# Weight matrices loaded in quarters instead of halves, instruction orders laid out anew, one subtraction per row tile moved from VectorE to GpSimd

## The edit

Each of the six halves of Wk, Wq and Wv is loaded as two quarters of 512 rows by 512 columns, twelve in all. Two are issued at the start, and each further one is issued when the one two places ahead has landed; each is a job of its own in GpSimd's order. A unit of PE waits for both quarters of its half. The in-place subtraction `finish` (128x1024 float32, once for each of the first 12 row tiles) runs on GpSimd. The durations, latencies, landing times and priorities of the model are new, so the orders of all engines are laid out anew.

```diff
@@ -187,30 +187,34 @@
         return unit_us(u) * (c1 - c0) / slots(u)
     if kind in ("qk", "pv"):
         s = key if kind == "qk" else key[0]
-        return (0.43 if kind == "pv" and key[1] == 2 else 0.22) * step_us(s)
+        return (0.431 if kind == "pv" and key[1] == 2 else 0.2155) * step_us(s)
     if kind == "exp":
-        return 0.22 + 0.855 * step_us(key)
+        return 0.16 + 0.854 * step_us(key)
     if kind == "mask":
-        return 0.55 * len(STEPS[key][1])
...
-LAG = {"pe": 0.36, "dve": 0.18, "act": 0.14, "pool": 0.15, "sp": 0.2}
+LAG = {"pe": 0.37, "dve": 0.3, "act": 0.26, "pool": 0.17, "sp": 0.2}
...
-WEIGHTS = {"K": [22.0, 62.0], "Q": [38.0, 72.0], "V": [49.0, 82.0]}
+WEIGHTS = {("wk", 0, 0): 14.0, ("wk", 0, 1): 22.0, ("wq", 0, 0): 31.0, ("wq", 0, 1): 40.0,
+           ("wv", 0, 0): 45.0, ("wv", 0, 1): 50.0, ("wk", 1, 0): 57.0, ("wk", 1, 1): 64.0,
+           ("wq", 1, 0): 69.0, ("wq", 1, 1): 74.0, ("wv", 1, 0): 79.0, ("wv", 1, 1): 84.0}
+LOADS = list(WEIGHTS)
...
-                    job("dve", "finish", s, ("final", s))
+                    job("pool", "finish", s, ("final", s))
...
-    job("pool", "weights", 1, ("weight", ("K", 0)))
-    job("pool", "weights", 2, ("weight", ("Q", 0)))
+    for i in range(2, 12):
+        job("pool", "load", i, ("weight", LOADS[i - 2]), ("load", i - 1) if i > 2 else None)
...
-            job("pool", "mask", s, ("exp", s), ("weights", 2), ("mask", s - 1) if s and masked(s - 1) else None)
+            job("pool", "mask", s, ("exp", s), ("load", 5), ("mask", s - 1) if s and masked(s - 1) else None)
...
-URGENT = {"ycopy": 5.6, "evict": 3.0, "exp": -0.1, "mask": 7.3, "bound": 5.3, "cmax": 3.5, "croot": 11.1,
-          "negc": -3.5, "zrow": 2.7, "zinv": 2.0, "zout": 5.7, "zback": 4.9, "rstd": -4.9, "final": -0.8,
-          "fadd": -6.5, "store": -5.7, "zstat": -0.3, "x1": -3.0, "resid": 13.6, "stats": -1.1, "weights": 9.5,
-          "turn": -9.2, "x1root": -6.5, "ln3": -4.0, "finish": 5.7, "zroot": -7.0, "zadd": 1.4, "xstat": 4.9,
-          "ones": -4.2, "square": 0.0, "feature": 3.4, "fstat": -0.5, "apply": 1.9, "ynorm": -2.0,
-          "froot": -10.7, "norm": 1.0, "token": 0.9}
-PACE = [1.153, 1.022, 1.024, 0.993]
-IDLE = [-0.08, 0.01, 0.05, 0.14]
+URGENT = {"ycopy": 1.7, "evict": 5.7, "exp": -1.5, "mask": 5.6, "bound": 8.9, "cmax": 6.5, "croot": 12.9,
+          "negc": -7.0, "zrow": 0.5, "zinv": 2.2, "zout": 12.6, "zback": 4.5, "rstd": -3.8, "final": -15.4,
+          "fadd": -7.0, "store": -11.5, "zstat": -4.5, "x1": -4.3, "resid": 20.8, "stats": -1.1,
+          "weights": 9.5, "turn": 7.3, "x1root": -6.5, "ln3": -2.3, "finish": 4.6, "zroot": -5.8, "zadd": -1.6,
+          "xstat": 8.7, "ones": -8.0, "square": -0.6, "feature": 4.7, "fstat": 10.7, "apply": 2.7,
+          "ynorm": -0.6, "froot": -8.4, "norm": 1.0, "token": -3.7, "load": -6.4}
+PACE = [0.967, 1.057, 1.016, 1.006]
+IDLE = [-0.12, 0.01, 0.01, 0.08]
...
-        x = max([landed[a] - (jobs[a][2] if a[0] == k[0] != "unit" and a in jobs else 0.0) for a in after], default=0.0)
+        x = max([landed[a] - (jobs[a][2] if a[0] == k[0] and a[0] not in ("unit", "pv") and a in jobs else 0.2 if
+                              a in jobs and jobs[a][0] == engine == "dve" else 0.0) for a in after], default=0.0)
...
         def weights_ready(u):
 
-            if u[0] in "KQ" and u[1] == 0 and u[2] % 4 == 0:
-                PE.wait_ge(s_w["wk" if u[0] == "K" else "wq", u[2] // 4], 16)
-            if u[0] == "V" and u[1:3] == (0, 0):
-                PE.wait_ge(s_w["wv", u[3]], 16)
+            for r in range(2):
+                if u[0] in "KQ" and u[1] == 0 and u[2] % 4 == 0:
+                    PE.wait_ge(s_w["wk" if u[0] == "K" else "wq", u[2] // 4, r], 16)
+                if u[0] == "V" and u[1:3] == (0, 0):
+                    PE.wait_ge(s_w["wv", u[3], r], 16)
...
-        def finish(s):
-            x = xr[s % 4]
-            V.wait_ge(s_fin, 2 * s + 2)
-            V.tensor_scalar(out=x[:], in0=x[:], scalar1=sml[:, s % 4, 1:2], scalar2=None,
-                            op0=ALU.subtract).then_inc(s_done, 1)
 
...
-        def load(name, dst, src, h):
-            G.dma_start(out=dst[:, :, 512 * h:512 * h + 512],
-                        in_=src[:, 512 * h:512 * h + 512].rearrange("(c p) f -> p c f", p=128)
-                        ).then_inc(s_w[name, h], 16)
+        def load(i):
+            name, h, r = LOADS[i]
+            dst, src = {"wk": (wkb, wk_d), "wq": (wqb, wq_d), "wv": (wvb, wv_d)}[name]
+            if i >= 2:
+                G.wait_ge(s_w[LOADS[i - 2]], 16)
+            G.dma_start(out=dst[:, 4 * r:4 * r + 4, 512 * h:512 * h + 512],
+                        in_=src[512 * r:512 * r + 512, 512 * h:512 * h + 512].rearrange("(c p) f -> p c f", p=128)
+                        ).then_inc(s_w[name, h, r], 16)
...
+        def finish(s):
+            x = xr[s % 4]
+            G.wait_ge(s_fin, 2 * s + 2)
+            G.tensor_scalar(out=x[:], in0=x[:], scalar1=sml[:, s % 4, 1:2], scalar2=None,
+                            op0=ALU.subtract).then_inc(s_done, 1)
+
         def mask(s):
             k, parts = STEPS[s]
+            if s == 0:
+                G.wait_ge(s_mk, 16)
             G.wait_ge(s_exp, s + 1)
...
-            elif kind == "weights" and key == 0:
-                G.memset(half[:], -0.5).then_inc(s_half, 1)
-                load("wk", wkb, wk_d, 0)
-                load("wq", wqb, wq_d, 0)
-                G.dma_start(out=mk[:].rearrange("p j f -> p (j f)"), in_=mk_d).then_inc(s_mk, 16)
-            elif kind == "weights" and key == 1:
-                G.wait_ge(s_w["wk", 0], 16)
-                load("wv", wvb, wv_d, 0)
-                load("wk", wkb, wk_d, 1)
-                G.wait_ge(s_half, 1)
-            elif kind == "weights":
-                G.wait_ge(s_w["wq", 0], 16)
-                load("wq", wqb, wq_d, 1)
-                load("wv", wvb, wv_d, 1)
-                G.wait_ge(s_mk, 16)
+            elif kind == "finish":
+                finish(key)
+            elif kind == "load":
+                if key == 0:
+                    G.memset(half[:], -0.5).then_inc(s_half, 1)
+                    G.wait_ge(s_half, 1)
+                load(key)
+                if key == 4:
+                    G.dma_start(out=mk[:].rearrange("p j f -> p (j f)"), in_=mk_d).then_inc(s_mk, 16)
             elif kind == "mask":
                 mask(key)
...
```

More of the change, by code:

```diff
@@ L189, in job_us @@
         s = key if kind == "qk" else key[0]
-        return (0.43 if kind == "pv" and key[1] == 2 else 0.22) * step_us(s)
+        return (0.431 if kind == "pv" and key[1] == 2 else 0.2155) * step_us(s)
     if kind == "exp":
-        return 0.22 + 0.855 * step_us(key)
+        return 0.16 + 0.854 * step_us(key)
     if kind == "mask":
-        return 0.55 * len(STEPS[key][1])
+        return 0.47 * len(STEPS[key][1])
     if kind == "evict":
-        return {"V": 0.7, "K": 0.6, "Q": 0.72}[key[0]]
+        return {"V": 0.61, "K": 0.5, "Q": 0.6}[key[0]]
@@ L197, in job_us @@
     if kind == "square":
-        return 0.97 if key[1] == "K" else 1.22
+        return 0.88 if key[1] == "K" else 1.13
     if kind == "norm":
[L200 to L205, removed]
+        return 0.48 if key[1] == "K" else 0.6
@@ new lines, in job_us @@
+    return {"turnin": 0.45, "stats": 1.51, "apply": 0.74, "rstd": 0.92 if kind == "rstd" and key >= 10 else 0.6,
+            "feature": 1.25 if kind == "feature" and key >= 10 else 0.93, "token": 0.4,
+            "bound": 0.8, "cmax": 0.16, "croot": 0.55, "negc": 0.2, "ycopy": 1.14, "zrow": 0.5, "zinv": 0.15,
+            "zout": 0.35, "zback": 0.5, "ynorm": 0.61, "zadd": 0.6, "zstat": 1.51, "zroot": 0.9, "x1": 1.27, "xstat": 1.51,
+            "x1root": 0.9, "ln3": 0.74, "turn": 1.25, "fadd": 0.6, "fstat": 1.51, "froot": 0.9, "final": 1.34,
+            "finish": 1.8, "store": 0.4, "resid": 0.4, "ones": 0.2, "load": 0.6}[kind]
@@ L234, in jobs_of @@
         if i >= 10:
-            job("sp", "token", i, ("apply", i - 3 if i >= 13 else i % 3), ("weight", ("V", 0)) if i == 10 else None)
+            job("sp", "token", i, ("apply", i - 3 if i >= 13 else i % 3), ("weight", ("wv", 0, 1)) if i == 10 else None)
         job("dve", "stats", i, ("token", i), ("apply", i - 2) if i >= 2 else None)
@@ L270, in jobs_of @@
                     if v[1] == 0 and v[2] % 4 == 0:
-                        after.append(("weight", ("K", v[2] // 4)))
+                        after.append(("weight", ("wk", v[2] // 4, 1)))
                 elif v[0] == "Q":
@@ L274, in jobs_of @@
                     if v[1] == 0 and v[2] % 4 == 0:
-                        after.append(("weight", ("Q", v[2] // 4)))
+                        after.append(("weight", ("wq", v[2] // 4, 1)))
                 elif v[0] == "V":
@@ L278, in jobs_of @@
                     if v[1:3] == (0, 0):
-                        after.append(("weight", ("V", v[3])))
+                        after.append(("weight", ("wv", v[3], 1)))
```

(26 more changed lines are left out.)

## What the kernel has to compute

```python
def reference(x, Wq, bq, Wk, bk, Wv, bv, Wp, bp, W, b, logits, u):
    h = _layernorm(x)
    q, k, v = heads(h @ Wq + bq), heads(h @ Wk + bk), heads(h @ Wv + bv)
    att = jnp.einsum('bhtd,bhsd->bhts', q, k) * (1.0 / math.sqrt(D))
    # causal, and every fourth key column is masked out
    att = jnp.where(mask == 0, -jnp.inf, att)
    y = jnp.einsum('bhts,bhsd->bhtd', softmax(att), v)
    x = x + _layernorm(y @ Wp + bp)
    idx = jnp.argmax(log_softmax(logits) - jnp.log(-jnp.log(u)))   # one of 8
    return x + _layernorm(_layernorm(x) @ W[idx] + b[idx])
```

## Where the time went without the edit

| | before |
|---|---|
| median of 3 | 782.27 us (781.10 to 785.45) |
| profiled execution | 780.96 us, span 779.8 us |
| spans of the cores | 763.3 to 779.8 us |
| PE busy | 674.5 us (86%) |
| ScalarE (ACT) busy | 504.3 us (65%) |
| VectorE (DVE) busy | 443.3 us (57%) |
| GpSimd (POOL) busy | 211.9 us (27%) |
| longest part of the chain that ended last | PE, 62% of the span |

### One profiled run, no edit

How to read it: one execution, slowest core, us unless ns; L and a number is a source line. 1 busy time by engine, 2 the same in 40 slices (tenths; PEclk the granted TensorE clock), 3 DMA queues, 4 the chain that set the end, 5 groups by cost and what they waited for, 6 DMA issues and landing times.

```text
span 779.8 us, 17454 instructions; the slowest of 8 cores (763.3 to 779.8 us)
## 1 busy us (share of the span) xinstructions
PE 674.5 (86%) x5691; PEld 354.0 (45%) x5691; DVE 443.3 (57%) x744; ACT 504.3 (65%) x568; POOL 211.9 (27%) x363
## 2 busy tenths in 40 slices
PE   1761699999989989999999989899999999879956
PEld 1420244445555445555555544444545545334422
DVE  5622428798777444434243323377677767567586
ACT  3430243423558777778888876798888888558236
POOL 0000303453535132102111142231333234661200
PEclk9995799999999999999999999999999999889979
DMA  9979508975653030020700034433222222212324
GB/s 204 183 106 162 112 14 170 209 191 149 151 113 108 16 96 16 29 56 16 123 16 16 16 59 78 164 43 82 68 84 83 83 71 81 83 57 66 107 71 135
DMA packets 81125, 71.88 MB, mean 92 GB/s; under 512 B 60432, under 2 KB 66832, under 8 KB 81040
## 3 DMA queue, kind: packets, MB, share of 16 engines
q1 hardware_dynamic: 71936, 59.36, 29.4%
q0 software_dynamic: 8736, 11.14, 9.5%
q10 hardware_dynamic: 368, 0.27, 0.1%
HBM read 60.66 MB, written 8.52 MB: 89 GB/s over the span
## 4 chain that ended last, share of the span: by engine, by line
PE 62%; issue 15%; DVE 7%; DMA 6%; POOL 4%; ACT 4%; SPq 1%; another core or an unknown queue 0%; DVEq 0%; POOLq 0%; ACTq 0%
PE pj L853 21%; PE yab L973 20%; PE sps L921 8%; PE pj L898 7%; ACT Pr L1404 3%; DMA zr<-yev 2%; POOL Pr L1536 2%; DMA xin<-xq 2%; PE sps L923 1%; DVE yev L1166 1%; DMA zb<-zscr 1%; SPq L1648 1%; PE sps L1023 1%; PE sps L985 1%; PE pj L1023 1%
## 5 line engine op out<-in xcount | busy, mean ns | idle before, releaser
L1404 ACT ACTIVATE Pr<-sps,negc 128x1024 bf16<-128x1024 f32 (+1 forms) x416 | 431.3, 1080 | 131.8 <-PE sps L923 112.7
L973 PE MATMUL yab<-Pr,Vsb 64*65 64x512 bf16 (+3 forms) x1900 | 279.9, 347 | 15.2 <-DVE yev L1166 5.8
L973 PEld LDWEIGHTS yab<-Pr,Vsb 64*65 64x65 bf16 x1900 | 118.6, 107 | 129.4 <-issue 91.0
L1536 POOL TENSOR_TENSOR Pr<-Pr,mk_sb 128x172 bf16<-128x172 bf16 x192 | 110.3, 592 | 225.3 <-ACT Pr L1404 224.5
L921 PE MATMUL sps<-QY,Ksb 64*128 64x512 bf16 (+2 forms) x480 | 154.4, 343 | 3.1 <-ACT QY L1386 0.9
L923 PE MATMUL sps<-QY,Ksb 64*128 64x512 bf16 (+2 forms) x480 | 154.9, 344 | 0.0
L1176 DVE TENSOR_TENSOR QY<-yev,zb 64x512 bf16<-64x512 f32 x64 | 47.3, 740 | 56.3 <-DMA zb<-zscr 55.3
L921 PEld LDWEIGHTS sps<-QY,Ksb 64*128 64x128 bf16 x480 | 44.6, 94 | 43.5 <-issue 18.4
L853 PE MATMUL pj<-wpb,QY 64*128 64x512 bf16 x384 | 57.6, 389 | 6.6 <-DVE ff L1231 5.6
L1166 DVE COPY yev<-yab 65x1024 f32<-65x1024 f32 x32 | 39.0, 1218 | 26.5 <-PE yab L973 26.2
L1078 DVE TENSOR_TENSOR Vsb<-pj,bvb 128x512 bf16<-128x512 f32 x48 | 31.7, 685 | 30.0 <-PE pj L853 25.1
(11 more groups left out here) (176 smaller groups left out, 844.2 us busy)
## 6 DMA issues: line engine op xcount, KB each, us to landing
xin<-xkv SPq DMA_DIRECT2D x21, 512.0 KB, 4.4
xr<-xq SPq DMA_DIRECT2D x16, 512.0 KB, 3.5
zb<-zscr SPq DMA_DIRECT2D x31, 256.0 KB
xin<-xq SPq DMA_DIRECT2D x12, 512.0 KB, 4.9
out<-xr SPq DMA_DIRECT2D x12, 512.0 KB, 2.7
wkb<-wk POOLq DMA_DIRECT2D x2, 1024.0 KB, 17.9
wqb<-wq POOLq DMA_DIRECT2D x2, 1024.0 KB, 14.7
wvb<-wv POOLq DMA_DIRECT2D x2, 1024.0 KB, 11.9
```

Of the source, the lines that this page charges most:

```text
L973: mm = PE.matmul(yab[0:65, 512 * hd + n0:512 * hd + n0 + w], Vsb[64 * row:64 * row + 64, c, 65 * h:65 * h + 65], Pr[64 * row:64 * row + 64 ...
L1404: A.activation(out=Pr[:, s % 4, :, 0:wide], in_=sps[s % 2][:, :, 0:wide], func=AF.Exp, bias=negc[:, k:k + 1], scale=0.125).then_inc(s_exp, 1)
L1536: op = G.tensor_tensor(out=view, in0=view, in1=mk[:, j:j + 1, :].broadcast_to([128, 2, BAND]), op=ALU.mult)
```

## Measured

Run time stayed within half a per cent, down by 0.48%.

| | before | after |
|---|---|---|
| median of 20 | 783.73 us (780.43 to 787.93) | 781.43 us (773.96 to 845.74) |
| ratio to before | | 0.9952, 95% interval 0.9928 to 0.9975 |
| profiled execution | 780.96 us, span 779.8 us | 780.5 us, span 778.9 us |
| spans of the cores | 763.3 to 779.8 us | 762.5 to 778.9 us |
| VectorE / GpSimd busy | 443.3 / 211.9 us | 434.8 / 233.3 us |

The highest time after is of an execution in which one die ran at a lower clock; the ratio leaves such ones out. The kernel became faster by 0.5%, some 4 us by the ratio (the medians of all executions differ by 2.3 us). The prediction had 770.6 us, 12 less than before.

The account below looks back on a forecast made before the run. PE was taken to be held at the start by GpSimd's weight issues, and over 0.9 busy in most later stretches. 782.3 - 16.2 (start) + 4 (given back) + 0.5 (subtraction and orders) = 770.6 us, range 763 to 780.

Parts of the forecast that it names:

- What held PE at the start: Start of the kernel: GpSimd standing in weight-half issues delays a LayerNorm root, VectorE and PE; quarters can take away 16.2 us.
- What of that lasts: After the start: busy DMA engines let second weight halves land only somewhat earlier, so 4 us of 16.2 is given back.
- The moved subtraction: Last subtraction, twelve times: 9.4 us off VectorE, 12 x about 2.1 us onto GpSimd, idle late; counted even.
- The new orders: Orders of the engines: 0.5 us lost in all, to GpSimd's idle time taken by the subtraction and to new orders.
- The strongest way to slower: GpSimd's order: quarter waits ahead of roots keep the idle, subtractions delay output-tile roots by 5 us: 787 us; slower 0.08.

## Looking back

### Why the prediction failed

**What held PE at the start: right.** The prediction said that GpSimd, stuck in issuing half-matrix loads, kept VectorE and so PE waiting, and that 16.2 us could be had there. In the kernel after the 17.25 us and 14.56 us waits are gone, and the first exponential starts 18 us earlier. With the quarter loads alone, all other orders untouched, the kernel took 765.98 us, ratio 0.9796: 16.0 us of 783.

**What of that lasts: undersized.** The prediction took 16.2 us of gain and gave back 4, because the DMA engines were busy. Nothing had to be given back: with the quarter loads alone the start was 16.0 us earlier at the first exponential and 16.2 us at the last. The range from 763 us would have held that kernel too.

**The moved subtraction: the step that failed.** The prediction counted the subtraction's move from VectorE to GpSimd as even. It put "12 x about 2.1 us on GpSimd", said that GpSimd "has idle time late", and let only a part of 0.5 us stand for roots that queue behind it. One subtraction took 2.9 us there against 0.78 on VectorE, and as the traces show it, the cost lies with those that stand behind it. Taken back to VectorE within the changed kernel it gave 772.77 us (0.9865 against 0.9952), so it costs about 7 us there. Put on GpSimd in the old orders, beside quarter loads, it cost 19 us (1.0040 against 0.9796). **This is the main cause of the small gain.** PE waited for diagonal masks queued behind it (10.2 us in place of 2.3, from 500 to 725 us, on one core, in the old orders). In the changed kernel VectorE waited 7.2 us for a root behind bias rows and a subtraction, and PE 7.9 us for VectorE. The subtraction also stands ahead of a store in SyncE's order and so ahead of a DMA that VectorE needs; with three of the twelve put behind the roots or masks that followed them, the kernel still took 780.19 us (0.9942). That the cost comes by these waits is read from the traces; how much of it is the place of a subtraction and how much its length stays open. The changed kernel's own model of the order (`job_us`) reckons 1.8 us for a subtraction, 1.1 us less than it took. The total idle time of GpSimd said nothing of this: it answers short requests, masks that PE waits for and roots that VectorE waits for.

**The new orders: priced at nothing.** "0.5 us lost" for the subtraction and the orders together. With the subtraction on VectorE in both, the new orders take 0.9865 and the old ones 0.9796, about 5 us more (the intervals overlap a little, but the lowest of the six times with the new orders, 768.92 us, lies above the median with the old ones, 765.98 us). With it on GpSimd the new orders are the better ones by about 7 us (0.9952 against 1.0040), though in the old orders the subtractions were put in by hand. So the new orders mend part of what the move costs, and lose elsewhere: PE's waits for VectorE between 100 and 225 us, on the slowest cores, were 17.6 us in the changed kernel and 9.7 us with old orders. Moving two reciprocals that waited for a DMA behind the evictions behind them brought the second query tile 6 us forward, and the last exponential 2 us (ratio 0.9920, not clear of 0.9952).

**The strongest way to slower: half seen.** It named roots delayed by 2 us subtractions, for 5 us, but tied to a start that does not improve. The delay came with a better start, and the masks, which it did not name, had a part in it.

**The sum as measured** depends on which part is put in first. Quarters -16, subtraction +19, new orders -7 make -4 us; quarters -16, new orders +5, subtraction +7 make -4 us too. The prediction had -12 for the quarters and +0.5 for the rest, where +12 was measured. In both sums the subtraction is the largest loss. The range, 763 to 780 us, did not hold 781.43 us; without the moved subtraction 772.77 us was measured, which lies in it, partly by luck: there 4 us given back for nothing stand against 5 us that the new orders cost.

### What to carry to other kernels

Before a pass is moved to an engine that "has idle time", list what stands behind it in that engine's fixed order and who waits for that: here twelve passes of 2.9 us, in place of 0.78 us on VectorE, cost 7 us net in one order and 19 us in another. List the stores and DMAs that wait for the pass too. A load that its engine stands in the issue of holds everything behind it; smaller pieces, two in flight, with short work between the last of them, took that away here, the three together. Time the parts of a change apart: a gain of 16 us and a loss of 12 looked like a change that does little.

### What the runs showed of the hardware

- A GpSimd float32 subtraction of a per-partition scalar, 128x1024, took 2.87 to 2.91 us on average (at 663.21 on core 0 of the kernel after, the next GpSimd instruction started 2.83 us later); VectorE took 0.78 us. A two-input float32 pass of the same shape on GpSimd took 2.12 us in the kernel before and 2.38 and 3.26 us in the kernel after, so the single 2.12 us was no sure measure for another operation. The Trainium skill, GPSIMD Engine Reference, Engine selection, calls one-input passes roughly line-rate on GpSimd; this trace does not agree, with 3.7 times VectorE's time. That section's advice, elementwise work on VectorE, is what the runs bear out.
- With half-matrix loads GpSimd stood 8.3 to 19.6 us in front of an issue, five times on the slowest core, and the trace names nothing that released it. With quarters, two in flight, it stood before the loads only where a landing or another engine released it, and no such stretch above 5 us is left on any core.
- After a wait of PE of 4.98 us the next 16 matmuls ran at about half rate (3.60 us for 1.92), and the stretch from 200 to 225 us has a granted clock of 0.86 on that core, between the levels of 1.2 and 2.4 GHz. The 16 after those took 2.88 us. So this wait cost another 2.6 us by the clock.
